# Reordering one step of a pipelined linear-attention transformer: state additions, keys times values, a bank ring and two transfers

**Profile.** The page is one execution under the profiler, slowest core; times in us unless marked ns, Lnnn a source line. Parts: engine busy times, 40 slices in busy tenths (PEclk is TensorE's granted clock), DMA queues, the critical chain, the costliest instruction groups (busy, mean ns, idle before and its releaser), DMA issues.

```text
span 2413.4 us, 135682 instructions
## 1 busy us (share of the span) xinstructions
PE 2152.6 (89%) x60744; PEld 1703.9 (71%) x60744; DVE 1709.4 (71%) x5549; ACT 1220.9 (51%) x2033; POOL 949.5 (39%) x1025
## 2 busy tenths in 40 slices
PE   4889899898989898989898989898989898999997
PEld 3667667677767676767676767677777777777776
DVE  3677786767676777777776777676777767677675
ACT  2445545454545455555554555545455554554542
POOL 3366564342424242424242434343333334332334
PEclk9899999999999999999999999999999999999998
DMA  6223222232222232222223222223222132333330
GB/s 109 63 55 63 59 50 55 48 76 45 54 47 56 47 76 45 56 49 56 48 55 64 52 49 54 47 56 68 56 46 57 39 64 43 73 73 68 70 73 29
DMA packets 114259, 138.35 MB, mean 57 GB/s; under 512 B 15248, under 2 KB 62992, under 8 KB 113680
## 3 DMA queue, kind: packets, MB, share of 16 engines
q1 hardware_dynamic: 113680, 129.67, 26.6%
HBM read 20.56 MB, written 8.39 MB: 12 GB/s over the span
## 4 chain that ended last, share of the span: by engine, by line
PE 67%; DVE 19%; issue 10%; POOL 4%; DMA 1%; SPq 0%; ACT 0%; POOLq 0%; DVEq 0%; ACTq 0%
PE G L336 14%; PE G L472 11%; PE B L433 10%; PE X L391 7%; PE B L422 6%; DVE cum L692 6%; DVE pw L675 5%; PE G L365 4%; PE G L373 4%; PE X L358 3%; PE G L457 3%; PE G L450 3%; DVE z L667 2%; DVE rden L709 1%; PE G L443 1%
## 5 line engine op out<-in xcount | busy, mean ns | idle before, releaser
L557 ACT ACTIVATE qk<-G,vec 128x512 f32<-128x512 f32 x192 | 132.0, 687 | 792.3 <-PE G L336 787.3
L675 DVE TENSOR_TENSOR pw<-X,cst 128x512 f32<-128x512 f32 x768 | 475.5, 680 | 34.7 <-PE X L391 33.7
L878 POOL TENSOR_TENSOR x_tok<-z,r 128x512 f32<-128x512 f32 x96 | 123.7, 1288 | 763.6 <-DVE z L667 763.6
L584 ACT ACTIVATE relu<-G,vec 128x512 f32<-128x512 f32 x384 | 263.8, 687 | 271.1 <-PE G L336 256.0
L472 PE MATMUL G<-w,relu 128*128 128x128 f32 x3072 | 392.8, 282 | 1.1 <-ACT relu L584 0.8
L472 PEld LDWEIGHTS G<-w,relu 128*128 128x128 f32 x3072 | 366.7, 196 | 18.2 <-issue 17.1
L336 PE MATMUL G<-h_dim,w 128*128 128x256 f32 (+1 forms) x1378 | 377.8, 415 | 0.9 <-ACT h_dim L614 0.9
L433 PE MATMUL B<-vbd,pw 128*32 128x18 f32 x24576 | 261.9, 186 | 100.4 <-issue 100.3
L433 PEld LDWEIGHTS B<-vbd,pw 128*32 128x32 f32 x24576 | 239.5, 109 | 149.3 <-issue 148.7
L391 PE MATMUL X<-qm,kf 32*64 32x128 f32 x12288 | 245.1, 281 | 49.0 <-DVE pw L675 42.0
L667 DVE TENSOR_SCALAR z<-t,mv,rstd 128x128 f32<-128x128 f32 x768 | 214.4, 343 | 104.2 <-POOL rstd L840 103.9
(11 more groups left out here) (69 smaller groups left out, 3368.9 us busy)
## 6 DMA issues: line engine op xcount, KB each, us to landing
pairs<-qk SPq DMA_DIRECT2D x384, 128.0 KB, 3.9
pairs<-sq SPq DMA_DIRECT2D x384, 128.0 KB, 4.3
xin<-in_x SPq DMA_DIRECT2D x16, 256.0 KB, 3.0
xe<-in_x SPq DMA_DIRECT2D x16, 256.0 KB, 3.0
result<-res SPq DMA_DIRECT2D x16, 256.0 KB, 3.1
xin<-result SPq DMA_DIRECT2D x16, 256.0 KB, 3.4
result<-x_tok SPq DMA_DIRECT2D x16, 256.0 KB, 3.7
w<-in_W SPq DMA_DIRECT2D x12, 256.0 KB, 4.8
```

The source lines that it names most:

```text
L584: act.activation(relu[:, k, :], bank_of[("h0", "h1", "h2", "h3")[k], b][:, :], ACT.Relu, bias=vec[:, b // NB, V_BF1 + k:V_BF1 + k + 1]).th ...
L675: v.tensor_tensor(pw[:, m, row, :].rearrange("p (a t) -> p a t", a=8), X[:, row, :].rearrange("p (a t) -> p a t", a=8), cst[:, C_CAUSAL:C_ ...
```

**Old kernel.**

| | before |
|---|---|
| time, median of 3 | 2417.98 us (2414.0 to 2418.98) |
| profiled execution | 2415.22 us, span 2413.4 us |
| TensorE matmul busy | 2152.6 us, 89% |
| VectorE busy | 1709.4 us, 71% |
| ScalarE busy | 1220.9 us, 51% |
| GpSimd busy | 949.5 us, 39% |
| chain that ended last | PE 67%, DVE 19%, issue 10%, POOL 4% |
| DMA queue q1 (the program's transfers) | 129.67 MB, 26.6% of 16 engines' span |
| DMA queue q8 (instruction) | 480 packets, 7.86 MB, 1.6% |

**Task.**

```python
xn = layernorm(x)
# one layer (6 of them); 16 heads of 8; 16 random features; out starts as xn
Qp, Kp = favor_phi(out @ Wq + bq), favor_phi(out @ Wk + bk)   # exp(+-u - |x|^2/2), u = x @ omega
V = out @ Wv + bv
kv_pre, ks_pre = running sums over earlier chunks of K^T V and of K
num = tril(Qp Kp^T) V + Qp kv_pre
den = tril(Qp Kp^T).sum + Qp ks_pre
a = num / (den + 1e-6)
h1 = layernorm(out + a @ Wo + bo) * g1 + be1
out = layernorm(h1 + relu(h1 @ W1 + bf1) @ W2 + bf2) * g2 + be2
# beside the layers
q = int8(round(xn / scale)), scale = max(|xn|) / 127 per row
return x + out + (q @ weight_q.T) * scale * weight_scale + bias
```

**Change tried.** It alters four orders. VectorE adds the states last in its step, and normalises z2 ahead of the division of the second attention half. TensorE runs the attention's first half ahead of the quantised transposes, the quantised product ahead of the attention's second half, and keys times values between the third and the fourth hidden product. The bank ring follows this order, so the attention's transposes take another tenant's bank. SyncE starts k's transfers after V's projection and q's after the third hidden product, in place of after the two halves of the attention.

```diff
         for g in steps:
             for what, u in (("wo", g.b), ("ff", g.c), ("k", g.p), ("z2", g.d), ("eT", g.quant(4)), ("kt0", g.f), ("kt1", g.f),
-                            ("q", g.p), ("z1", g.b), ("v", g.f), ("h0", g.b), ("h1", g.b), ("kv", g.f), ("h2", g.b), ("h3", g.b),
-                            ("e", g.quant(4)), ("x0", g.x), ("att", g.a)):
+                            ("q", g.p), ("z1", g.b), ("v", g.f), ("h0", g.b), ("h1", g.b), ("e", g.quant(4)), ("h2", g.b),
+                            ("kv", g.f), ("h3", g.b), ("x0", g.x), ("att", g.a)):
...
                     ck.wait("logits_ready", g.p - 1, 4, 4)
-                    for j in range(2):
-                        if g.a is not None:
-                            ck.wait("attended", g.a, 2, j + 1)
-                        set_beside(g.p, j)
+                    if g.f is not None:
+                        ck.wait("v_projected", g.f, 1, 1)
+                    set_beside(g.p, 0)
+                    if g.b is not None:
+                        ck.wait("hidden_ready", g.b, 4, 3)
+                    set_beside(g.p, 1)
...
                 if g.f is not None:
                     logits(g.f)
-                if e is not None:
-                    transpose_quantised(e)
                 if g.a is not None:
                     attend_states(g.a, 0)
                     attend_values(g.a, 0)
+                if e is not None:
+                    transpose_quantised(e)
...
                     hidden(g.b, 1, g.pieces[1])
+                if e is not None:
+                    multiply_quantised(e)
                 if g.a is not None:
                     attend_values(g.a, 1)
+                if g.b is not None:
+                    hidden(g.b, 2, g.pieces[2])
                 if g.f is not None:
                     keys_values(g.f)
                 if g.b is not None:
-                    hidden(g.b, 2, g.pieces[2])
                     hidden(g.b, 3, g.pieces[3])
-                if e is not None:
-                    multiply_quantised(e)
...
                     store_values(g.f)
-                if g.pre is not None:
-                    dve.wait_ge(s[f"x_loaded{g.pre % 2}"], 16 * (g.pre // 2 + 1))
-                    ck.wait("z0_ready", g.pre - 1, 1, 1)
-                    norm_stats(xin[:, g.pre % 2, :], 0, lambda: ck.wait("stats0", g.pre, 4, 4), "stats0", "mv0")
-                if g.a is not None:
-                    divide(g.a, 1)
-                if g.f is not None:
-                    add_states(g.f)
                 if g.c is not None:
                     ck.wait("rstd2", g.c, 1, 1)
...
                     normalise(z2, t2, 2, "z2_ready")
+                if g.pre is not None:
+                    dve.wait_ge(s[f"x_loaded{g.pre % 2}"], 16 * (g.pre // 2 + 1))
+                    ck.wait("z0_ready", g.pre - 1, 1, 1)
+                    norm_stats(xin[:, g.pre % 2, :], 0, lambda: ck.wait("stats0", g.pre, 4, 4), "stats0", "mv0")
+                if g.a is not None:
+                    divide(g.a, 1)
...
                 e = g.quant(4)
                 if e is not None:
                     rescale(e)
+                if g.f is not None:
+                    add_states(g.f)
```

More of the change, by code:

```diff
@@ L796, in _ @@
                     store_values(g.f)
+                if g.c is not None:
+                    ck.wait("rstd2", g.c, 1, 1)
+                    if g.c <= U - NB:
+                        ck.wait("z2_transposed", g.c - 1, 1, 1)
+                    ck.wait("x_scaled", g.c - 1, 1, 1)
+                    normalise(z2, t2, 2, "z2_ready")
                 if g.pre is not None:
```

**Predicted.** TensorE, 89% busy, was taken to set the pace. Terms of -20, -25, +10 and -25 us sum to -60, of which 50 was taken: 2368 us, range 2310 to 2420.

**After the run.** Change in run time: -1.0%.

| | before | after |
|---|---|---|
| time, median | 2415.99 us (4 runs, 2412.21 to 2418.98) | 2390.36 us (4 runs, 2386.63 to 2394.31) |
| ratio to before | 1 | 0.9895, 95% interval 0.9872 to 0.9918 |
| profiled execution | 2415.22 us, span 2413.4 us | 2391.58 us, span 2389.8 us |
| TensorE matmul busy | 2152.6 us, 89% | 2187.9 us, 92% |
| chain: PE, DVE, issue | 67%, 19%, 10% | 88%, 4%, 7% |

The change is 25.6 us (1.05%) faster.

What follows compares the result with a forecast made beforehand.

Steps and rivals of the forecast that it cites:

- three gains in its sum: Transposes' wait for state additions, -20 us; TensorE's waits for masks, some 25 us back; gap in the attention's second half, -25 us.
- a gain that was sized 42 us too small: Scores' masks: z2 fits into VectorE's idle time, masks start about 1.1 us earlier; some 25 of 42.0 us back.
- The transfers' term: Attention's second half: k's transfers start about 4 us later, a quarter of the 100.3 us "issue" gap comes back, -25 us.
- its strongest way to a slower kernel: k's and q's transfers, back to back, double the gap: +100 us against -35 elsewhere, 2483 us; chance of slower 0.11.
- The 20 us for the attention's transposes: Attention's transposes take the third hidden product's bank, need only the division, no longer wait for the last state addition: -20 us.
- The price that the new order pays: Fourth hidden product waits for the rescale in 16 steps, at most 1.12 us each, by estimate +10 us.
- a reserve of 10 us for longer gaps: Whole kernel: faster work reaches the next fetch sooner, part may return as longer gaps; 50 taken of the -60 us sum.

**Why the prediction was right, and where its terms were wrong.**

The prediction said 2368 us, faster, within 2310 to 2420; measured were 2390.36 us. The direction held and the time lies in the range, but of the three gains in its sum only one showed up in the time, and that one was much too small. That the sum still came out 22 us from the measured time is luck: a gain that was sized 42 us too small, a gain of 25 us that was a loss of 35, and one of 20 us that did not come nearly cancel.

**The main cause of the gain is the move of z2 ahead of the second division, worth 67 us.** Alone on the kernel before it gave 2353.1 us against 2420.5. TensorE had waited 42.0 us for masks of scores that VectorE made late after the quantiser's work; with the move 2.5 us are left. By the two profiles TensorE's idle time fell by 48 us (260.8 to 212.8) and its busy time by 14 (2152.6 to 2138.6). The prediction saw the place and the reason (z2's 1.11 us fits into VectorE's idle time ahead of the division) and counted 25 us. What it missed is what z2 releases. GpSimd's two operations on x_tok, 1.3 us each, read z2 and start when it is done. In the kernel before they ran beside the quantiser's operations on VectorE, and these took longer than with z2 early: in the 16 steps that work out the quantiser's scale, a tiny operation of 128x4 took 748 ns in place of 170, and four others 502 in place of 287 each; in the 16 steps that round, one took 1375 ns in place of 427. A step with the scale so lost 1.11 us to z2 and 4 x 0.215 + 0.58 = 1.44 us more beside GpSimd. That fits the waits: 33 of the 42.0 us stood in those 16 steps, some 2 us in each, and 7 us in the steps that round (worked out from the trace's records). With the move, GpSimd works while VectorE waits for TensorE. The trace of the kernel before already had a hint: 0.74 us for a 128x4 operation beside 0.18 us for the reciprocal of the same size. The Trainium skill (SBUF — State Buffer, Who interferes with whom) says that VectorE's tensor_scalar can take a port pair that it shares with GpSimd, and that the later of the two then blocks, while tensor_reduce never contends on this chip; the traces agree on both, the reduce taking 679 and 678 ns.

Some of the 67 us is TensorE's clock. TensorE's timeline in the kernel before, and the stretch after its wait (the last three columns are granted clock, DMA share and GB/s):

```profile
1521.74 1.95 PE L472 MATMUL G<-w,relu 128*128 128x128 f32 x16
1525.85 1.27 PE L391 MATMUL X<-qm,kf 32*64 32x128 f32 x64 [2.16 <-DVE pw L675]
1527.05 3.57 PE L472 MATMUL G<-w,relu 128*128 128x128 f32 x16
```

```profile
1526.80:1530.20 3.40, 3.40 (x31) 3.15 (x16) 3.40 (x7) 0.00 (x0) 0.00 (x0) 0.51 0.02 5
```

After 2.16 us of waiting for masks the clock was granted at 0.51, the 1.2 GHz level, and 16 products of the feed-forward layer took 3.57 us where 16 took 1.95 just before. Between 200 and 2300 us the kernel before had nine stretches at that level, and the kernel with z2 early has none (worked out from the trace's clock records). Busy time of the feed-forward product is 392.8 us before and 383.7 with z2 early, 9 us less.

**The transfers' term had the wrong sign: it was counted as 25 us won, and the move costs about 35.** With the rest of the change in place and both transfers started as before, the kernel took 2355.8 us, ratio 0.9739 against 0.9895, intervals clear of each other. (On the kernel before, without the rest of the change, the move cost only 0.3%.) The step that failed is that a quarter of the gap inside the attention's second half comes back. The reading of the gap was right: TensorE out of instructions, their packets held up by these transfers. TensorE's instructions come in packets of 256, the gaps lie multiples of 256 instructions apart, and a packet took about 1.0 us with the transfers quiet and 1.4 to 1.7 us while they ran. With a quarter of the bytes in the transfers the gaps of the kernel before fell from 100.3 us to 35.1 in the attention's second half, and the time by 4.4%. The gap in that half also fell as said, and further, to 46.5 us. But each step needs another packet in the scores that follow, and the later transfers weigh on that one, which took 1.71 us in place of 1.35 (medians): gaps there rose from 5.7 to 81.2 us, and the products that they cut were busy for 276.5 us in place of 245.1. The prediction had named a longer gap as its strongest way to a slower kernel, but in the attention's half; it came in the scores. Of the starts that were run, late q's behind early k's cost most: with k's transfers early again and q's left late, the kernel took 2423.7 us, 68 more than with both early. Late k's with early q's were not run. Why one product of delay costs so much is shown only as far as the gaps and the cut scores show it.

**The 20 us for the attention's transposes did not arrive.** The transposes wait for the state additions because they take the bank of keys times values, and the new order of banks was to end that. The wait did go in ordinary steps, 20.3 us in total before and 9.2 after. Yet all parts of the change but the transfers together took 2355.8 us, no less than z2 alone at 2353.1 with its 20.3 us of that wait still in place. Between these two profiles TensorE's idle time did fall, from 212.8 to 196.2 us, but its busy time rose from 2138.6 to 2161.7. The wide products, now with keys times values between the third and the fourth, are busy for 409.7 us in place of 375.7, which is enough to hide the gain; that this is the reason was not tried by itself. Their rows, with z2 alone and then with all parts but the transfers:

```profile
L336 PE MATMUL G<-h_dim,w 128*128 128x256 f32 (+1 forms) x1378 | 375.7, 413 | 0.9 <-ACT h_dim L614 0.9
```

```profile
L336 PE MATMUL G<-h_dim,w 128*128 128x256 f32 (+1 forms) x1378 | 409.7, 427 | 5.1 <-DVE qe L769 4.2 <-ACT h_dim L615 0.9
```

The price that the new order pays, a wait for the quantised product's rescale in 16 steps, was about right: 7.6 us where 10 were counted.

In sum, 67 us from z2, nothing that can be told from zero from TensorE's order, the ring and the later additions, and some 35 lost to the transfers leave about 30; measured are 25.6. Against what the transfers cost, the prediction had only a reserve of 10 us for longer gaps.

**What to carry to other kernels.**

Before pricing a reordered operation, follow who starts when it ends: here 1.1 us on VectorE released GpSimd work that cost VectorE more than the operation itself, and one operation that took four times as long as its equal beside it was the sign. Where TensorE runs many small products, look for gaps without a releaser at even distances in its instruction order, weight loads and waits counted. Here they were instruction packets, and moving a DMA moved the gap to the next packet rather than removing it. So try each transfer's start by itself, and look at the next crowded stretch as well.

**What the runs showed of the hardware that was not expected.**

- TensorE at about 1280 instructions a step, weight loads and waits counted, is held up by its instruction fetch: 124.8 us of gaps in the kernel before (100.3 + 14.9 + 5.7 + 3.9), and 106 us of time gone with three quarters of k's and q's bytes left out.
- A gap costs more than its length: a scores run of 64 products that is cut after the 17th takes 0.47 + 0.97 us without the gap, 63 uncut ones 1.14 us in the chain of waits of the kernel before. Over the whole run the scores were busy for 276.5 us cut and 249.8 whole.
- A VectorE operation on 128x4 elements took 748 ns beside GpSimd's tensor_tensor and 170 ns without it.
